# Making the low fp16 part of z on VectorE from SBUF in place of an fp32 copy in PSUM: a one-core scan and ternary-product kernel

## The chip, the cores and the metric

The kernel runs on one core of one Trainium2 chip. The metric is the device time of one execution in microseconds. A difference of less than about 0.5% (6.5 us) can't be told from no change for this kernel.

## The reference, cut to what matters

Input x has 2 sequences of 8192 rows with 512 features. The block first runs a gated scan, then a product with ternary weights:

```
x = x + layernorm( scan_block( layernorm(x) ) )
        # alpha = sigmoid(xn Wa + ba), u = xn WB + bB, h[t] = alpha[t] h[t-1] + u[t], y = h WC + bC + D x
x = x + layernorm( ffn( layernorm(x) ) )
        # xh = z @ H / sqrt(512), z = layernorm(x), H is the 512 x 512 Hadamard matrix
        # s = max|xh| / 7 by row, q = clip(round(xh / s), -8, 7) * s
        # ffn = q @ ternary(weight).T
```

This case is about z, the input of the Hadamard product.

## The kernel before, in words

The rows are cut into 128 tiles of 128 rows by 512 features. The loop runs over "beats" s = 0, 1, ..., and in beat s every engine works through a list of steps, each for another tile: tile t6 = s - 6 is in its scan, t10 = s - 10 has its first block's result added, t11 is in the butterflies, t12 is split and transposed, t13 is quantized, t14 multiplied with the ternary weights, t15 finished. There is no planner: each engine's order in a beat is written out by hand, and semaphores join the engines. One beat turns out one tile. The names below are those of the program; the profile cuts buffer numbers and digits off.

Hadamard step. H is a product of small factors. GpSimd makes the two outermost butterfly stages of x1 (tile `xt`, fp32, SBUF): L857 and L858 write the sum and the difference of halves to `w1`, L864 and L865 do the second stage into `w2` (fp32, SBUF, two buffers, a part of WC_raw; the profile calls it WC_raw). TensorE does the rest with a 128 x 128 sign matrix in fp16. So that fp16 loses nothing that matters, the scaled row z = w2 * r (r is the row's factor from the layer norm, `rs`) is split: z16[0] = fp16(z) and z16[1] = fp16(z - z16[0]). Before the change:

- ScalarE, L727, copies w2 * r in fp32 to the PSUM bank `TB`, and raises `zs_done`. It waits for `bf2_done` (w2 is there), `pows_done` (r is there) and `lo2_done` (TB was read for the tile before).
- ScalarE, L732, casts w2 * r to fp16 as z16[0], and raises `hi2_done`.
- VectorE, L400, subtracts: z16[1] = TB - z16[0], and raises `lo2_done`.
- SyncE then sends the DMA transpose of both parts to `zT`; TensorE, L603, multiplies it with the signs into the bank `XH`.
- GpSimd's second stage for tile t11 waits, before it overwrites a buffer of `w2`, until both readers of that buffer (`hi2_done`, `zs_done`) are through with the tile two back.

Order on VectorE in a beat (what this case needs of it): L375 (largest magnitude of XH), L379, L391 (the scan), L395, L400 (the low part of z), L403, L409 (evicts YY), L413, L417, L420, L425, L430, L434, L438, L443, L447 to L473 (small ones), L476 (output), L480 (x1, written to `xt`). L480 starts GpSimd's L857 in the next beat.

Order on GpSimd in a beat: L857, L858, L864, L865 (butterflies), L871 (`dx`, waits for VectorE's L409), L874 (low part of h), L878 (a power for t10), L846 (low part of n), L838 (powers). All of them read SBUF.

Order on TensorE: FF (L579), UU (L548, waits for VectorE's scan of the same beat), AL (L548), XH (L603), YY (L567).

Set-up work runs in the same lists in the first beats; VectorE's L304, L314 and L329 belong to it. L304 and L329 have the form `scalar_tensor_tensor` with both tensor inputs in SBUF, L304 with the types of the changed step (fp32 and fp16 in, fp16 out).

Of the kernel before, what the change touches and what calls it, by code (L numbers as in the profile page):

```python
# [21 lines left out]
ALU = mybir.AluOpType  # L22
ACT = mybir.ActivationFunctionType
# [23 lines left out]
def gated_scan_ternary_block(nc, x, Wa, ba, WB, bB, WC, bC, D, lw, lb, FW, ident, signs, out):  # L47
# [9 lines left out]
    XS, DXS, OS, SS = ROUND_BEATS, 8, 4, 16  # L57

    with ExitStack() as ctx:
        def sb(name, shape, dt=F32):  # L60
            return ctx.enter_context(nc.sbuf_tensor(name, shape, dt))

        def bank(name):
            return ctx.enter_context(nc.psum_tensor(name, [P, DM], F32))
# [27 lines left out]
        w2 = WC_raw[:, 2:4, :]  # L92
        w1 = sb("w1", [P, DM])
        z16 = sb("z16", [P, 2, 2, DM], F16)
# [17 lines left out]
        rs = sb("rs", [P, SS, 4])  # L112
# [30 lines left out]
        TB, AL, UU, XH, YY0, YY1, FF0, FF1 = [bank(n) for n in ("TB", "AL", "UU", "XH", "YY0", "YY1", "FF0", "FF1")]  # L143
        YY, FF = (YY0, YY1), (FF0, FF1)

        def state_bank(t):


            return YY1 if t < G and t % 2 else UU

        def turned(n):
# [15 lines left out]
         w_turned, w_hi, w_lo, wlb_done, sums_done, top_done, wc_hi, bias_cast, bias_scaled, diag_done, bnx_done, aggx_done, tx_done,  # L167
         pows_done, nbx_done, er_done, gr_done, n1_done, hi1_done, lo1_done, AL_done, U_done,
         sig_done, uev_done, scan_done, hhi_done, hlo_done, dx_done, Y_done, yev_done, bny_done, aggy_done,
         ty_done, powy_done, x1_done, shy_done, shifted_done, sqz_done, tz_done, zs_done, bf1_done,  # L170
         bf2_done, hi2_done, lo2_done, XH_done, amax_done, step_done, recip_done, q_done, q16_done, F_done,
         fev_done, bnf_done, aggf_done, tf_done, shf_done, shift_done, final_done) = [sem(n) for n in (
            "lw_loaded", "lb_loaded", "ident_loaded", "row_loaded", "d_loaded", "wc_loaded", "fw_loaded", "memset_done", "prep_v",
# [1 line left out]
            "wc_hi", "bias_cast", "bias_scaled", "diag_done", "bnx_done", "aggx_done", "tx_done", "pows_done", "nbx_done", "er_done", "gr_done",  # L175
            "n1_done", "hi1_done", "lo1_done", "AL_done", "U_done", "sig_done", "uev_done", "scan_done",
            "hhi_done", "hlo_done", "dx_done", "Y_done", "yev_done", "bny_done", "aggy_done", "ty_done",
            "powy_done", "x1_done", "shy_done", "shifted_done", "sqz_done", "tz_done",             "zs_done", "bf1_done", "bf2_done", "hi2_done", "lo2_done", "XH_done", "amax_done", "step_done",
            "recip_done", "q_done", "q16_done", "F_done", "fev_done", "bnf_done", "aggf_done", "tf_done", "shf_done",
            "shift_done", "final_done")]  # L180

        def wait(eng, s, count):

            if count > 0:
                eng.wait_ge(s, count)

        def live(tile):

            return 0 <= tile < TILES
# [19 lines left out]
        def _(dve):  # L209
# [161 lines left out]
            def beat(s):  # L371
                t1, t6, t9, t10, t11, t12, t13, t14, t15 = s - 1, s - 6, s - 9, s - 10, s - 11, s - 12, s - 13, s - 14, s - 15
# [23 lines left out]
                                            ALU.max, ALU.mult).then_inc(step_done, 1)  # L396
                if live(t12):
                    wait(dve, hi2_done, t12 + 1)
                    wait(dve, zs_done, t12 + 1)
                    nc.vector.tensor_tensor(z16[:, t12 % 2, 1, :], TB[:, :], z16[:, t12 % 2, 0, :], ALU.subtract).then_inc(lo2_done, 1)  # L400
                if live(t15):
                    wait(dve, pows_done, t15 + 14 + 1)
                    nc.vector.tensor_scalar(t_f[:, t15 % SS, :], mv_f[:, t15 % SS, 0:1], rs[:, (t15 + 14) % SS, 3:4], mv_x[:, t15 % SS, 0:1],  # L403
# [1 line left out]
                if live(t10):  # L405
# [4 lines left out]
                                                   in1=dx[:, t10 % DXS, :], op0=ALU.mult, op1=ALU.add).then_inc(yev_done, 1)  # L410
# [10 lines left out]
                if live(t14):  # L421
                    wait(dve, F_done, t14 + 1)
                    if live(t10):
                        wait(dve, bny_done, t10 + 1)
                    nc.vector.scalar_tensor_tensor(out=FF[t14 % 2][:, :], in0=FF[t14 % 2][:, :], scalar=qs[:, t14 % SS, :],  # L425
                                                   in1=swbc[:, :], op0=ALU.mult, op1=ALU.mult).then_inc(fev_done, 1)
# [47 lines left out]
                if live(t15):  # L474
                    wait(dve, shift_done, t15 + 1)
                    nc.vector.scalar_tensor_tensor(out=ob[:, t15 % OS, :], in0=FF[t15 % 2][:, :], scalar=rs[:, (t15 + 14) % SS, 3:4],  # L476
                                                   in1=ob[:, t15 % OS, :], op0=ALU.mult, op1=ALU.subtract).then_inc(final_done, 1)
                if live(t10):
                    wait(dve, shifted_done, t10 + 1)
                    nc.vector.scalar_tensor_tensor(out=xt[:, t10 % XS, :], in0=YY[t10 % 2][:, :], scalar=rs_y[:, t10 % SS, :],  # L480
                                                   in1=xt[:, t10 % XS, :], op0=ALU.mult, op1=ALU.subtract).then_inc(x1_done, 1)
                prepare(s)

            beats(dve, beat)


# [126 lines left out]
        def _(act):  # L613
# [107 lines left out]
            def beat(s):  # L721
                t1, t5, t6, t10, t11, t12, t13, t15 = s - 1, s - 5, s - 6, s - 10, s - 11, s - 12, s - 13, s - 15
                if live(t12):
                    wait(act, bf2_done, t12 + 1)
                    wait(act, pows_done, t12 + 11 + 1)
                    wait(act, lo2_done, t12)
                    nc.scalar.activation(TB[:, :], w2[:, t12 % 2, :], ACT.Copy, scale=rs[:, (t12 + 11) % SS, 2:3]).then_inc(zs_done, 1)  # L727
                if live(t12):
                    wait(act, bf2_done, t12 + 1)
                    wait(act, pows_done, t12 + 11 + 1)  # L730
                    wait(act, z_turned[t12 % 2], 16 * (t12 // 2))
                    nc.scalar.activation(z16[:, t12 % 2, 0, :], w2[:, t12 % 2, :], ACT.Copy, scale=rs[:, (t12 + 11) % SS, 2:3]).then_inc(hi2_done, 1)  # L732
                if live(t11):
                    wait(act, x1_done, t11 + 1)
                    nc.scalar.activation(YY[t11 % 2][:, :], xt[:, t11 % XS, :], ACT.Square, accum_out=ssz[:, t11 % SS, :]).then_inc(sqz_done, 1)
                if live(t6):
                    wait(act, scan_done, t6 + 1)
                    if t6 % G == 0:
                        wait(act, Y_done, t6 - G)
                    nc.scalar.activation(hT[:, (t6 // G) % 2, 0, t6 % G, :], hf[:, (t6 // G) % 2, t6 % G, :],  # L740
                                         ACT.Copy).then_inc(hhi_done, 1)
                if live(t15):
                    wait(act, shf_done, t15 + 1)
                    wait(act, stored[t15 % OS], 16 * (t15 // OS) + 16)
                    nc.scalar.activation(ob[:, t15 % OS, :], xt[:, t15 % XS, :], ACT.Identity, bias=t_f[:, t15 % SS, :], scale=-1.0).then_inc(shift_done, 1)  # L745
                if live(t13):
                    wait(act, recip_done, t13 + 1)
                    wait(act, q16_done, t13)
                    nc.scalar.activation(qm[:, :], XH[:, :], ACT.Copy, bias=ROUND, scale=qi[:, t13 % SS, :]).then_inc(q_done, 1)  # L749
                if live(t1):  # L750
                    wait(act, nbx_done, t1 + 1)
                    wait(act, lo1_done, t1 - 1)
                    wait(act, dx_done, t1 - 1)
                    nc.scalar.activation(n1[:, t1 % 2, :], xt[:, t1 % XS, :], ACT.Identity, bias=nb_x[:, t1 % SS, :],  # L754
                                         scale=rs[:, t1 % SS, 0:1]).then_inc(n1_done, 1)
                if live(t13):
                    wait(act, q_done, t13 + 1)
                    wait(act, F_done, t13 - 1)
                    nc.scalar.activation(q16[:, t13 % 2, :], qm[:, :], ACT.Copy, bias=-ROUND).then_inc(q16_done, 1)
                if live(t1):  # L760
                    wait(act, n1_done, t1 + 1)
                    if t1 % G == 0:
                        wait(act, AL_done, t1 - G)
                    wait(act, n_turned[t1 % 2], 16 * (t1 // 2))
                    nc.scalar.activation(n16[:, t1 % 2, 0, :], n1[:, t1 % 2, :], ACT.Copy).then_inc(hi1_done, 1)  # L765
                if live(t5):
                    wait(act, U_done, t5 + 1)
                    if t5 == 0:
                        act.wait_ge(prep_v, ready["su"])
                    nc.scalar.activation(state_bank(t5)[:, :], state_bank(t5)[:, :], ACT.Identity, bias=bu[:, t5 % G:t5 % G + 1],  # L770
                                         scale=su[:, t5 % G:t5 % G + 1]).then_inc(uev_done, 1)
                if live(t10):
                    wait(act, shy_done, t10 + 1)
                    nc.scalar.activation(xt[:, t10 % XS, :], xt[:, t10 % XS, :], ACT.Identity, bias=t_y[:, t10 % SS, :],  # L774
                                         scale=-1.0).then_inc(shifted_done, 1)
                if live(t5):
                    wait(act, AL_done, t5 + 1)
                    wait(act, scan_done, t5 - 1)
                    if t5 == 0:
                        act.wait_ge(prep_v, ready["ba"])  # L780
                    nc.scalar.activation(al[:, t5 % 2, :], AL[:, :], ACT.Sigmoid, bias=bap[:, t5 % G:t5 % G + 1],  # L781
                                         scale=saA[:, t5 % G:t5 % G + 1]).then_inc(sig_done, 1)
                prepare(s)
# [5 lines left out]
        def _(pool):  # L789
# [58 lines left out]
            def beat(s):  # L848
                t2, t6, t10, t11 = s - 2, s - 6, s - 10, s - 11
# [9 lines left out]
                if live(t11):  # L859
                    wait(pool, bf1_done, t11 + 1)  # L860
                    wait(pool, hi2_done, t11 - 1)
                    wait(pool, zs_done, t11 - 1)
                    (a0, a1), (o0, o1) = halves(w1[:, :], 2), halves(w2[:, t11 % 2, :], 2)
                    nc.gpsimd.tensor_tensor(o0, a0, a1, ALU.add)  # L864
                    nc.gpsimd.tensor_tensor(o1, a0, a1, ALU.subtract).then_inc(bf2_done, 1)  # L865
# [119 lines left out]
```

## Time and profile before

| | |
|---|---|
| median of 3 runs | 1307.02 us (1302.44, 1307.02, 1307.62) |
| the profiled execution | 1303.0 us, of which the span from the first to the last instruction is 1300.9 us |
| busy in the span | PE 1212.8 us (93%), DVE 1191.8 (92%), POOL 1034.6 (80%), ACT 1020.9 (78%) |
| the chain that ended last | PE 88%, DVE 3%, issue 3%, ACT 2%, POOL 2%, DMA 2% |
| L727, ACT, TB<-WC_raw | 128 instructions, 683 ns each, 87.4 us busy |
| L732, ACT, z<-WC_raw | 128 instructions, 710 ns each |
| L400, DVE, z<-TB,z | 128 instructions, 682 ns each, 87.3 us busy |

PE is TensorE's matmuls, PEld its weight loads, DVE is VectorE, ACT ScalarE, POOL GpSimd. Times in rows are us unless marked ns. Two instructions of one engine can overlap by some hundredths of a us in the records, so start-to-start distances say more than durations. The span has a head (weights and first tiles, to about 138 us), a long steady stretch, and a tail from about 1190 us in which loads, and later projections, have run out.

### The profile page before, as it was taken

Reading aid. Unit: us, or ns where it says so; the run is one execution under the profiler, and the core shown is the slowest. Engines: PE = TensorE matmul, PEld = TensorE weight load, DVE = VectorE, ACT = ScalarE, POOL = GpSimd, SP = SyncE. Lnnn points to the kernel's source line nnn. Section 1 sums busy time; section 2 is a strip of 40 time slices with the busy share of each in tenths; the row PEclk is TensorE's granted clock in tenths of the full one; section 3 lists DMA queues with packets and bytes.
Section 4 is the critical chain, followed back from the end, with each engine's and each line's share of the span. In section 5 each row is a group of like instructions: output and inputs, shape, how many; then the busy total and the mean of one; then the engine's idle time right before and its main releaser. Section 6 shows DMA issues by size and latency. Waiting matters only on the chain.

```text
span 1300.9 us, 22509 instructions
## 1 busy us (share of the span) xinstructions
PE 1212.8 (93%) x6278; PEld 583.8 (45%) x6344; DVE 1191.8 (92%) x3266; ACT 1020.9 (78%) x1715; POOL 1034.6 (80%) x1189
## 2 busy tenths in 40 slices
PE   1858999999999999999999999999999999999963
PEld 1424444444444444444444444444444444444421
DVE  5566899999999999999999999999999999999886
ACT  3745888888888888888888888888888888888664
POOL 5477888888888888888888888888888888888652
PEclk8879999999999999999999999999999999999995
DMA  8222556666665665655656666566556565655233
GB/s 253 58 49 61 102 123 134 123 133 124 132 123 134 124 132 124 133 124 132 123 133 123 133 124 133 124 132 124 133 124 132 123 133 122 134 121 119 74 81 89
DMA packets 381612, 157.83 MB, mean 121 GB/s; under 512 B 346032, under 2 KB 346160, under 8 KB 381488
## 3 DMA queue, kind: packets, MB, share of 16 engines
q1 hardware_dynamic: 381488, 156.41, 55.7%
q8 instruction: 50, 0.82, 0.3%
q14 instruction: 74, 0.61, 0.2%
HBM read 38.90 MB, written 33.55 MB: 56 GB/s over the span
## 4 chain that ended last, share of the span: by engine, by line
PE 88%; DVE 3%; issue 3%; ACT 2%; POOL 2%; DMA 2%; SPq 0%; POOLq 0%; ACTq 0%; DVEq 0%
PE YY L567 25%; PE UU L548 25%; PE AL L548 24%; PE FF L579 8%; PE XH L603 4%; PE YY L562 1%; POOL rs L838 1%; DMA zT<-z 0%; DMA qT<-q 0%; POOL dx L871 0%; DMA cols<-in_L_attn_ln_w_dram 0%; POOL n L846 0%; DVE YY L409 0%; ACT n L754 0%; DVE hf L391 0%
## 5 line engine op out<-in xcount | busy, mean ns | idle before, releaser
L548 PE MATMUL UU<-nT,WBT 128*128 128x512 f16 x1512 | 352.3, 383 | 21.7 <-DVE hf L391 19.9
L567 PE MATMUL YY<-WCT,hT 128*128 128x512 f16 x1536 | 354.1, 380 | 3.5
L548 PE MATMUL AL<-nT,WaT 128*128 128x512 f16 x1536 | 352.4, 379 | 0.0
L871 POOL TENSOR_TENSOR dx<-n,Dbc 128x512 f32<-128x512 f32 x128 | 162.6, 1270 | 105.3 <-DVE YY L409 98.5
L548 PEld LDWEIGHTS UU<-nT,WBT 128*128 128x128 f16 x1512 | 148.8, 99 | 204.8 <-DVE hf L391 22.2
L548 PEld LDWEIGHTS AL<-nT,WaT 128*128 128x128 f16 x1536 | 150.3, 98 | 181.2
L567 PEld LDWEIGHTS YY<-WCT,hT 128*128 128x128 f16 x1536 | 150.7, 98 | 167.8 <-issue 2.3
L838 POOL TENSOR_TENSOR rs<-ve,pw 128x4 f32<-128x4 f32 x142 | 144.1, 1015 | 66.9 <-DVE ve L473 60.2
L774 ACT ACTIVATE xt<-xt,t_y 128x512 f32<-128x512 f32 x128 | 92.4, 722 | 102.0 <-DVE t_y L465 101.8
L846 POOL TENSOR_TENSOR n<-n 128x512 f16<-128x512 f32 x128 | 149.8, 1171 | 8.2 <-ACT n L765 8.2
L874 POOL TENSOR_TENSOR hT<-hf,hT 128x512 f16<-128x512 f32 x128 | 148.3, 1159 | 6.0 <-ACT hT L740 6.0
L391 DVE TENSOR_TENSOR_SCAN hf<-al,hf,UU 128x512 f32<-128x512 f32 x120 | 152.6, 1271 | 0.0
L579 PE MATMUL FF<-ternT,qT 128*128 128x512 f16 x512 | 134.8, 387 | 5.8 <-DMA qT<-q 5.0
L781 ACT ACTIVATE al<-AL,cols 128x512 f32<-128x512 f32 x128 | 99.3, 776 | 45.3 <-PE AL L548 45.0
L857 POOL TENSOR_TENSOR w<-xt 128x256 f32<-128x256 f32 x128 | 93.2, 728 | 40.7 <-DVE xt L480 40.7
L745 ACT ACTIVATE ob<-xt,t_f 128x512 f32<-128x512 f32 x128 | 92.4, 722 | 33.9 <-DVE t_f L403 33.6
L749 ACT ACTIVATE qm<-XH,qi 128x512 f32<-128x512 f32 x128 | 87.9, 687 | 33.3 <-DVE qi L417 33.3
L425 DVE SCALAR_TENSOR_TENSOR FF<-FF,qs,swbc 128x512 f32<-128x512 f32 x128 | 97.1, 758 | 16.7 <-PE FF L579 3.4
L754 ACT ACTIVATE n<-xt,nb_x,rs 128x512 f32<-128x512 f32 x128 | 102.7, 803 | 6.0 <-POOL dx L871 5.1
L770 ACT ACTIVATE UU<-UU,cols 128x512 f32<-128x512 f32 x126 | 94.3, 748 | 10.4 <-PE UU L548 10.4
L480 DVE SCALAR_TENSOR_TENSOR xt<-YY,rs_y,xt 128x512 f32<-128x512 f32 x128 | 96.1, 751 | 6.2 <-ACT xt L774 4.8
L864 POOL TENSOR_TENSOR WC_raw<-w 128x256 f32<-128x256 f32 x128 | 92.9, 726 | 10.0
(147 smaller groups left out, 2129.5 us busy)
## 6 DMA issues: line engine op xcount, KB each, us to landing
xt<-in_L_attn_x_dram SPq DMA_DIRECT2D x128, 256.0 KB, 3.3
out_dram<-ob SPq DMA_DIRECT2D x128, 256.0 KB, 3.3
nT<-n SPq DMA_TRANSPOSE x128, 3.1
zT<-z SPq DMA_TRANSPOSE x128, 3.0
qT<-q SPq DMA_TRANSPOSE x128, 2.4
hf<-in_L_attn_W_B_w_dram SPq DMA_DIRECT2D x4, 256.0 KB, 5.1
hf<-in_L_attn_W_alpha_w_dram SPq DMA_DIRECT2D x4, 256.0 KB, 5.8
WC_raw<-in_L_attn_W_C_w_dram SPq DMA_DIRECT2D x1, 1024.0 KB, 8.2
```

Source lines behind the costliest of these rows:

```text
L391: nc.vector.tensor_tensor_scan(hf[:, (t6 // G) % 2, t6 % G, :], al[:, t6 % 2, :], state_bank(t6)[:, :], start, ALU.mult, ALU.add).then_inc ...
L425: nc.vector.scalar_tensor_tensor(out=FF[t14 % 2][:, :], in0=FF[t14 % 2][:, :], scalar=qs[:, t14 % SS, :], in1=swbc[:, :], op0=ALU.mult, op ...
L480: nc.vector.scalar_tensor_tensor(out=xt[:, t10 % XS, :], in0=YY[t10 % 2][:, :], scalar=rs_y[:, t10 % SS, :], in1=xt[:, t10 % XS, :], op0=A ...
L548: last = nc.tensor.matmul(bk[:, :], WT[:, wh, c, (a % G) * P:(a % G + 1) * P], nT[:, i_par, nh, c, :], start=p == 0 and c == 0, stop=p == ...
L567: last = nc.tensor.matmul(YY[n % 2][:, :], hT[:, par, hh, c, i * P:(i + 1) * P], WCT[:, wh, c, :], start=False, stop=c == C - 1 and hh == 1)
L579: last = nc.tensor.matmul(FF[t14 % 2][:, :], qT[:, t14 % 2, c * P:(c + 1) * P], ternT[:, c, :], start=c == 0, stop=c == C - 1)
L754: nc.scalar.activation(n1[:, t1 % 2, :], xt[:, t1 % XS, :], ACT.Identity, bias=nb_x[:, t1 % SS, :], scale=rs[:, t1 % SS, 0:1]).then_inc(n1 ...
L781: nc.scalar.activation(al[:, t5 % 2, :], AL[:, :], ACT.Sigmoid, bias=bap[:, t5 % G:t5 % G + 1], scale=saA[:, t5 % G:t5 % G + 1]).then_inc( ...
L838: nc.gpsimd.tensor_tensor(rs[:, s % SS, :], ve[:, s % SS, :], pw[:, 0:4], ALU.pow).then_inc(pows_done, 1)
L846: nc.gpsimd.tensor_tensor(n16[:, t1 % 2, 1, :], n1[:, t1 % 2, :], n16[:, t1 % 2, 0, :], ALU.subtract).then_inc(lo1_done, 1)
L871: nc.gpsimd.tensor_tensor(dx[:, t2 % DXS, :], n1[:, t2 % 2, :], Dbc[:, :], ALU.mult).then_inc(dx_done, 1)
L874: nc.gpsimd.tensor_tensor(hT[:, (t6 // G) % 2, 1, t6 % G, :], hf[:, (t6 // G) % 2, t6 % G, :], hT[:, (t6 // G) % 2, 0, t6 % G, :], ALU.sub ...
```

## The change

The PSUM copy goes. VectorE makes the low part in one instruction from w2 in SBUF: z16[1] = w2 * r - z16[0]. `zs_done` goes with the copy, and GpSimd's second butterfly stage waits for `lo2_done` in its place. Nothing else moves in any engine's list.

```
 VectorE, tile t12:
                     wait(dve, hi2_done, t12 + 1)
-                    wait(dve, zs_done, t12 + 1)
-                    nc.vector.tensor_tensor(z16[:, t12 % 2, 1, :], TB[:, :], z16[:, t12 % 2, 0, :], ALU.subtract).then_inc(lo2_done, 1)
+                    nc.vector.scalar_tensor_tensor(out=z16[:, t12 % 2, 1, :], in0=w2[:, t12 % 2, :], scalar=rs[:, (t12 + 11) % SS, 2:3],
+                                                   in1=z16[:, t12 % 2, 0, :], op0=ALU.mult, op1=ALU.subtract).then_inc(lo2_done, 1)
 ScalarE:
-                if live(t12):
-                    wait(act, bf2_done, t12 + 1)
-                    wait(act, pows_done, t12 + 11 + 1)
-                    wait(act, lo2_done, t12)
-                    nc.scalar.activation(TB[:, :], w2[:, t12 % 2, :], ACT.Copy, scale=rs[:, (t12 + 11) % SS, 2:3]).then_inc(zs_done, 1)
 GpSimd, before the second butterfly stage of t11:
                     wait(pool, hi2_done, t11 - 1)
-                    wait(pool, zs_done, t11 - 1)
+                    wait(pool, lo2_done, t11 - 1)
```

## Rows read from the trace of the kernel before

**Rows 1.** Busy us (instructions) by stretch: PE, PEld, DVE, ACT, POOL; clock, DMA share, GB/s.

```profile
600.00:700.00 100.00, 99.68 (x524) 48.06 (x529) 97.09 (x271) 82.92 (x140) 84.12 (x97) 1.00 0.62 130
```

**Rows 2.** Chain that ended last, in 600 to 640 us, by line.

```profile
by line: PE AL L548 31.3%; PE YY L567 27.7%; PE UU L548 25.9%; PE FF L579 8.6%; PE XH L603 5.6%; PE YY L562 1.1%; issue 0.4%
```

**Rows 3.** Timeline, beat from 313.69: start, us, engine, line, out<-in, [idle before <-releaser].

```profile
313.69 0.75 DVE L480 SCALAR_TENSOR_TENSOR xt<-YY,rs_y,xt 128x512 f32<-128x512 f32 x1
313.80 0.61 PE L603 MATMUL XH<-S,zT 128*128 128x128 f16 x8
314.45 0.69 DVE L375 TENSOR_REDUCE amx<-XH 128x1 f32<-128x512 f32 x1
315.18 1.27 DVE L391 TENSOR_TENSOR_SCAN hf<-al,hf,UU 128x512 f32<-128x512 f32 x1
316.41 0.68 DVE L400 TENSOR_TENSOR z<-TB,z 128x512 f16<-128x512 f32 x1
317.92 2.75 PE L548 MATMUL UU<-nT,WBT 128*128 128x512 f16 x12
322.99 0.75 DVE L480 SCALAR_TENSOR_TENSOR xt<-YY,rs_y,xt 128x512 f32<-128x512 f32 x1
```

**Rows 4.** Timeline of VectorE and GpSimd, beat from 156.81.

```profile
156.81 0.75 DVE L480 SCALAR_TENSOR_TENSOR xt<-YY,rs_y,xt 128x512 f32<-128x512 f32 x1
157.48 0.68 DVE L375 TENSOR_REDUCE amx<-XH 128x1 f32<-128x512 f32 x1
159.13 0.72 POOL L864 TENSOR_TENSOR WC_raw<-w 128x256 f32<-128x256 f32 x1
159.43 0.68 DVE L400 TENSOR_TENSOR z<-TB,z 128x512 f16<-128x512 f32 x1
159.81 0.72 POOL L865 TENSOR_TENSOR WC_raw<-w 128x256 f32<-128x256 f32 x1
160.03 0.27 DVE L403 TENSOR_SCALAR t_f<-mv_f,rs,mv_x 128x1 f32<-128x1 f32 x1
161.10 1.27 POOL L871 TENSOR_TENSOR dx<-n,Dbc 128x512 f32<-128x512 f32 x1 [0.57 <-DVE YY L409]
165.93 0.75 DVE L480 SCALAR_TENSOR_TENSOR xt<-YY,rs_y,xt 128x512 f32<-128x512 f32 x1
```

**Rows 5.** Timeline of VectorE: L480 at the two ends of the steady stretch.

```profile
138.57 0.75 DVE L480 SCALAR_TENSOR_TENSOR xt<-YY,rs_y,xt 128x512 f32<-128x512 f32 x1 [0.67 <-ACT xt L774]
...
1187.50 0.75 DVE L480 SCALAR_TENSOR_TENSOR xt<-YY,rs_y,xt 128x512 f32<-128x512 f32 x1
```

**Rows 6.** Timeline of VectorE and GpSimd in the head, 96 to 99 us.

```profile
96.71 0.78 POOL L864 TENSOR_TENSOR WC_raw<-w 128x256 f32<-128x256 f32 x1
96.95 1.09 DVE L329 SCALAR_TENSOR_TENSOR FW_raw<-FW_raw,cols,ob 128x512 f32<-128x512 f32 x1
97.45 1.17 POOL L865 TENSOR_TENSOR WC_raw<-w 128x256 f32<-128x256 f32 x1
```

**Rows 7.** Line L329: duration in ns, least, median, most; first and last start.

```profile
L329 DVE SCALAR_TENSOR_TENSOR FW_raw<-FW_raw,cols,ob x4: 752/1094/1097, 83.1 to 106.5; 128x512 f32<-128x512 f32 x4
```

**Rows 8.** Timeline of VectorE and GpSimd in the head, 71 to 76 us.

```profile
71.59 3.07 DVE L304 SCALAR_TENSOR_TENSOR WCT<-xt,one,WCT 128x2048 f16<-128x2048 f32 x1
72.73 2.94 POOL L846 TENSOR_TENSOR n<-n 128x512 f16<-128x512 f32 x1 [0.21 <-ACT n L765]
```

**Rows 9.** Timeline of VectorE, a late L443 in the steady stretch.

```profile
265.32 0.70 DVE L443 BATCH_NORM_STATS2 st_f<-FF 128x6 f32<-128x512 f32 x1 [0.46 <-DVE st_x L438]
```

**Rows 10.** Timeline in the head, 110 to 113 us.

```profile
110.72 0.69 ACT L727 ACTIVATE TB<-WC_raw,rs 128x512 f32<-128x512 f32 x1
...
112.09 0.69 DVE L400 TENSOR_TENSOR z<-TB,z 128x512 f16<-128x512 f32 x1 [3.09 <-ACT z L732]
```

**Rows 11.** Timeline in the tail, 1251 to 1252 us.

```profile
1251.39 0.73 POOL L858 TENSOR_TENSOR w<-xt 128x256 f32<-128x256 f32 x1
1251.82 0.69 DVE L400 TENSOR_TENSOR z<-TB,z 128x512 f16<-128x512 f32 x1 [0.40 <-ACT z L732]
```

More of the change, by code:

```diff
@@ L169, in gated_scan_ternary_block @@
          sig_done, uev_done, scan_done, hhi_done, hlo_done, dx_done, Y_done, yev_done, bny_done, aggy_done,
-         ty_done, powy_done, x1_done, shy_done, shifted_done, sqz_done, tz_done, zs_done, bf1_done,
+         ty_done, powy_done, x1_done, shy_done, shifted_done, sqz_done, tz_done, bf1_done,
          bf2_done, hi2_done, lo2_done, XH_done, amax_done, step_done, recip_done, q_done, q16_done, F_done,
@@ L177, in gated_scan_ternary_block @@
             "hhi_done", "hlo_done", "dx_done", "Y_done", "yev_done", "bny_done", "aggy_done", "ty_done",
-            "powy_done", "x1_done", "shy_done", "shifted_done", "sqz_done", "tz_done",             "zs_done", "bf1_done", "bf2_done", "hi2_done", "lo2_done", "XH_done", "amax_done", "step_done",
+            "powy_done", "x1_done", "shy_done", "shifted_done", "sqz_done", "tz_done",             "bf1_done", "bf2_done", "hi2_done", "lo2_done", "XH_done", "amax_done", "step_done",
             "recip_done", "q_done", "q16_done", "F_done", "fev_done", "bnf_done", "aggf_done", "tf_done", "shf_done",
```

## The prediction

> **What bounds the kernel now.** I read the busy times of a steady stretch first. TensorE works 99.68 of 100 us at the full granted clock of 1.00, VectorE 97.09; ScalarE (82.92) and GpSimd (84.12) have room [rows 1]. The chain of waits agrees: in 40 us it is TensorE alone [rows 2]. So taking 128 x 683 ns = 87 us of copies from ScalarE gives nothing in the steady stretch. But VectorE is only some 2.6 us in 100 behind, and the change turns its instruction into another. Hence the question: how much longer may VectorE's beat get?
>
> Two beats in the timeline answer it. In the first, L480 starts at 313.69 and 322.99, a beat of 9.30. XH ends at 313.80 + 0.61 = 314.41, and L375, which reads XH, starts at 314.45: VectorE waits there for TensorE, 0.76 after L480 started [rows 3]. In the second, VectorE is behind TensorE and waits for it nowhere: L375 starts 157.48 - 156.81 = 0.67 after L480, and the beat takes 165.93 - 156.81 = 9.12 [rows 4]. This is VectorE's own beat. **VectorE's slack is 9.30 - 9.12 = 0.18 us a beat**; what the changed step costs beyond that is paid in every beat.
>
> **The changed step, worked out.** Before, L400 reads TB from PSUM and z16[0] from SBUF. The new instruction reads both w2 and z16[0] from SBUF while GpSimd, which reads SBUF too, is in the middle of its butterflies. No steady instruction of VectorE reads two tiles from SBUF; the set-up has some. L329 (two fp32 inputs in SBUF) takes 752 ns at best but 1094 at the median [rows 7]. One long case shows why: L329 is issued at 96.95, 0.24 after GpSimd's L864 began; it ends at 98.04. GpSimd's next, L865, is issued at 97.45 and takes 1.17 instead of the 0.72 of the steady beat [rows 4, 6]. L864 was to end at 96.71 + 0.78 = 97.49, so VectorE's instruction ended 0.55 after it: with its 0.75 of work it got its data 0.20 before the end of L864's record. Then L865 ended at 98.62, 0.58 after VectorE. They took turns: VectorE waited for the GpSimd instruction under way, the next GpSimd instruction waited for VectorE. The set-up's L304, with exactly the new step's types, shows the same on GpSimd's side: L846, begun under it, takes 2.94 [rows 8], ending at 75.67, 1.01 after L304's end at 74.66.
>
> Now the same pair in the steady beat. VectorE asks at 159.43 (where L400 stands); L864 began at 159.13 and ends at 159.85 [rows 4]. So this is the case at 96.95 again, line for line on GpSimd. The new instruction ends 0.55 after L864: 160.40. The next on VectorE starts some 0.08 before the end of a long one (L480: 0.75 long, followed after 0.67), so L403 starts at 160.32 instead of 160.03. **Cost: +0.29 a beat**, of which 0.07 is the longer instruction (0.75 for 0.68) and the rest the wait. It can't be dodged by coming earlier: GpSimd's butterflies start from L480, as VectorE's beat does, so both move together.
>
> VectorE's beat becomes 9.12 + 0.29 = 9.41, longer than TensorE's 9.30. The bound changes engine.
>
> **The sum.** From L480 at 138.57 to L480 at 1187.50 there are 113 beats in 1048.9 us [rows 5]. After: 113 x 9.41 = 1063.3, **+14.4**. Further terms:
>
> - Now and then VectorE stands still by itself, as before L443 at 265.32, 0.46 instead of 0.11, some 0.35 too much [rows 9]. Seven beats of the stretch have such a stop, of 9.41 to 9.66 us; together they exceed 9.30 by 1.8. Before, the slack took this back in the next two beats; with none left it stays: **+1.8**.
> - TensorE runs ahead until it waits for the scan. Before, the scan ends at 315.18 + 1.27 = 316.45 and UU starts at 317.92, 1.47 later [rows 3]. That lead is spent in the five beats from 1187 in which loads have ended and VectorE is the shorter one again: **-1.5**.
> - In the head L400 waits for ScalarE, the copy's 0.69 being in front of the cast [rows 10]. With the copy gone three such beats start up to 0.69 - 0.07 earlier, not all of it on the path: **-1.5** (0 to -1.9).
> - In the tail L400 waits 0.40 for ScalarE [rows 11], five such beats. The new instruction can go 0.4 earlier, but then meets L858 at 1251.39: if VectorE is first, -0.33 a beat; if L858 is, the new step ends 0.55 after 1252.12, and L403 starts some 0.2 late. Ends +1.0 and -1.7; I take **-0.4**, the middle.
>
> Costed at nothing: GpSimd's L865, 0.45 later, hidden by the 0.57 that GpSimd waits for L409 before L871 [rows 4] (L409 itself moves by 0.29, so the cover even grows); without the cover, L878 and VectorE's L465 would be late. GpSimd's wait on the low part in place of the copy concerns a tile two back, finished nearly a beat earlier. The zT transpose on SyncE's queue is issued 0.29 later, about 0.9 after the scan's end; XH, which needs it, stands behind UU and AL, which start at the scan's end and take some 2.6 us each [rows 3], so 4 us are left for it to land; the transposes behind it on the queue are sent later in the beat than that, each when its own data is there.
>
> Sum: 14.4 + 1.8 - 1.5 - 1.5 - 0.4 = **+12.8 us**. The profiled execution took 1303.0, so 1315.8. Its four known times lie in two groups (1302.44 and 1303.0, 1307.02 and 1307.62); the median of the runs is in the upper one. I add half of the distance, 2 us: **1318 us**, 0.8% slower than 1307.02.
>
> The Trainium skill, page "SBUF — State Buffer", section "Who interferes with whom", says that a VectorE instruction with two SBUF inputs contends with a GpSimd instruction that reads SBUF, and that the second to come is blocked fully until the first has finished. The rows agree on who waits, but VectorE got in 0.20 before the end of L864's record. By the page's words the step would end 0.75 after 159.85; that is the second rival below.
>
> **Bounds of the step.** Below: no wait, and 0.75 - 0.68 = +0.07, or nothing if an SBUF source makes it no longer than L400. Above: VectorE misses its turn, and waits for L865 as well: L865 ends at 160.53, the step at 161.08, L403 at 161.00, +0.97. I take the case at 96.95, which is the nearest row: same GpSimd line, same distance, back-to-back GpSimd work.
>
> **Rivals.**
>
> 1. *The step finds SBUF free, TensorE stays the bound (not slower).* Place: between L395 and L403. Price: +0.07, beat 9.19, under 9.30, so the steady stretch keeps its length; head and tail give back 1.5 to 3.6. Time 1300 to 1306. It decides as long as the cost stays under the slack of 0.18. For: 752 ns was seen once, beside a running GpSimd power instruction on 4 columns. Against: each of the three L329 issued beside a 256-column butterfly took 1.09 or more. 12%.
> 2. *The GpSimd instruction holds to its recorded end.* L403 0.20 later than I say: +0.49, beat 9.61, 113 x 9.61 = 1085.9, +37.0; with the other terms +35.4, 1338 to 1342. For: records of GpSimd are rough. Against: three cases of L329 and L304 end as with 0.20. 8%.
> 3. *VectorE misses its turn to L865.* +0.97, beat 10.09, 113 x 10.09 = 1140.2, +91; about 1395. Against: in each back-to-back case of the head VectorE came between. 4%.
> 4. *The lead, the head and the tail outweigh the steady cost, or more than 0.5% is gained.* Needs all of -1.5 and -1.9 and -1.7 and a beat at or under 9.30; even so -5.1, which does not reach 6.5. 3%.
>
> The forecast has 73%. Its own range is 1310 to 1328: 0.05 a beat either way is 6 us, the two groups of runs another 2. For 8 in 10 the range goes to rival 2: **1307 to 1341**. Slower by over 0.5%: most of the forecast, rivals 2 and 3: 0.82. Within 0.5%: rival 1 and the forecast's low edge: 0.15. Faster: 0.03.
>
> **What would show it.** The new line on VectorE at a mean near 0.95 to 1.0 us (752 would be rival 1, 1.2 rival 2, 1.7 rival 3). GpSimd's L865 near 1.2 instead of 0.72. Beats of 9.41 in the steady stretch; VectorE near 99% busy, TensorE at about 98.5%, waiting for the scan before UU; L375 0.67 after L480 in every beat. ScalarE's busy time 87 us less. The prediction is wrong if L864 no longer runs when VectorE asks, which a shift of 0.3 between the two engines would do, or if VectorE's beat of 9.12 hides a wait for TensorE that I took for its own work.

## The result, and the profile after

The changed kernel took 1316.32 us (median of 5 runs, 1315.40 to 1317.59), beside 1302.83 us for the kernel before (5 runs, 1302.35 to 1307.62). The ratio is 1.0092, 95% interval 1.0070 to 1.0114: slower by 0.9%. The profiled execution has a span of 1315.8 us, 14.9 more than before.

The page of the changed kernel: busy time by engine, then the chain that ended last, by engine.

```profile
PE 1230.1 (93%) x6344; PEld 576.4 (44%) x6344; DVE 1210.7 (92%) x3266; ACT 940.4 (71%) x1587; POOL 1090.8 (83%) x1189
...
PE 52%; DVE 27%; issue 10%; POOL 6%; DMA 2%; ACT 2%; SPq 0%; DVEq 0%; POOLq 0%; ACTq 0%
```

ScalarE lost 80 us of work and the span grew all the same. VectorE and GpSimd do the same number of instructions and are busy 19 and 56 us longer. TensorE's share of the chain, 88% before, is 52% now; VectorE's went from 3 to 27%.

The busy times of the changed kernel in the stretch that [rows 1] shows of before:

```profile
600.00:700.00 100.00, 99.42 (x518) 46.57 (x516) 97.09 (x263) 75.40 (x129) 88.09 (x97) 1.00 0.60 130
```

This view hides the change of bound: TensorE still shows 99.42. A matmul's record is 379 ns long in both kernels, but the twelve of UU take 2.75 together, so they start some 0.22 apart and each record runs on into the next. A short wait then leaves no gap: in the beat below UU starts at 602.38, before FF's records end at 602.44, and yet it starts 0.97 after FF, where it started 0.87 after it in the kernel before (605.22 and 606.09). The counts of 524 and 518 matmuls don't show it either, since some records are missing from the trace of the kernel before (6278 of 6344 are there). The waits tell what bounds it. The waits of TensorE's weight loads for VectorE's scan (us in total, times, longest), first in the changed kernel:

```profile
PEld UU L548 <- DVE hf L391: 70.7, 109, 19.6
```

and in the kernel before:

```profile
PEld UU L548 <- DVE hf L391: 22.2, 4, 17.8
```

UU's loads wait for the scan 109 times in place of 4. One beat of the changed kernel shows the whole exchange (timeline; start, us, engine, line), with the two ends of the steady stretch, to stand beside [rows 3 to 5]:

```profile
138.02 0.75 DVE L480 SCALAR_TENSOR_TENSOR xt<-YY,rs_y,xt 128x512 f32<-128x512 f32 x1 [0.67 <-ACT xt L769]
...
599.66 0.75 DVE L480 SCALAR_TENSOR_TENSOR xt<-YY,rs_y,xt 128x512 f32<-128x512 f32 x1
600.33 0.68 DVE L375 TENSOR_REDUCE amx<-XH 128x1 f32<-128x512 f32 x1
601.05 1.27 DVE L391 TENSOR_TENSOR_SCAN hf<-al,hf,UU 128x512 f32<-128x512 f32 x1
601.41 1.03 PE L579 MATMUL FF<-ternT,qT 128*128 128x512 f16 x4
601.98 0.73 POOL L859 TENSOR_TENSOR WC_raw<-w 128x256 f32<-128x256 f32 x1
602.28 0.98 DVE L399 SCALAR_TENSOR_TENSOR z<-WC_raw,rs,z 128x512 f16<-128x512 f32 x1
602.38 2.76 PE L548 MATMUL UU<-nT,WBT 128*128 128x512 f16 x12
602.66 1.18 POOL L860 TENSOR_TENSOR WC_raw<-w 128x256 f32<-128x256 f32 x1
603.18 0.26 DVE L403 TENSOR_SCALAR t_f<-mv_f,rs,mv_x 128x1 f32<-128x1 f32 x1
604.25 1.27 POOL L866 TENSOR_TENSOR dx<-n,Dbc 128x512 f32<-128x512 f32 x1 [0.41 <-DVE YY L409]
...
609.08 0.75 DVE L480 SCALAR_TENSOR_TENSOR xt<-YY,rs_y,xt 128x512 f32<-128x512 f32 x1
...
1202.68 0.75 DVE L480 SCALAR_TENSOR_TENSOR xt<-YY,rs_y,xt 128x512 f32<-128x512 f32 x1
```

The low part (L399) is issued 0.30 us after GpSimd's butterfly L859 began. That butterfly ends at 602.71 and the low part at 603.26, 0.55 later: it had to wait. GpSimd's next, L860, is issued under it and takes 1.18 instead of 0.72. L403 comes 0.90 after the low part's start, where it came 0.60 after it in [rows 4]. L375 follows L480 by 0.67, so VectorE no longer waits for TensorE, and UU starts at 602.38, just after the scan ends (601.05 + 1.27 = 602.32). The beat is 609.08 - 599.66 = 9.42, and the 113 beats take 1202.68 - 138.02 = 1064.66 us, 15.73 more than before. The groups of the low part and of the two butterflies (busy, mean ns | idle before) show that nearly every tile pays (the low part's shortest, 0.74, are in the tail):

```profile
L399 DVE SCALAR_TENSOR_TENSOR z<-WC_raw,rs,z 128x512 f16<-128x512 f32 x128 | 123.4, 964 | 5.6 <-ACT z L727 5.6
...
L860 POOL TENSOR_TENSOR WC_raw<-w 128x256 f32<-128x256 f32 x128 | 145.7, 1138 | 0.0
L859 POOL TENSOR_TENSOR WC_raw<-w 128x256 f32<-128x256 f32 x128 | 92.9, 726 | 10.0
```

### The profile page after: what moved, and what is told of

Same layout as the page of the kernel before. It is cut to its first block, busy times and chain, and to the rows that moved or that the text cites. A ratio compares the mean times of both kernels' runs of the same rounds, so it can differ in the third digit from the quotient of the medians.

```text
span 1315.8 us, 22191 instructions
## 1 busy us (share of the span) xinstructions
PE 1230.1 (93%) x6344; PEld 576.4 (44%) x6344; DVE 1210.7 (92%) x3266; ACT 940.4 (71%) x1587; POOL 1090.8 (83%) x1189
## 4 chain that ended last, share of the span: by engine, by line
PE 52%; DVE 27%; issue 10%; POOL 6%; DMA 2%; ACT 2%; SPq 0%; DVEq 0%; POOLq 0%; ACTq 0%
PE UU L548 15%; PE YY L567 14%; PE AL L548 14%; PE FF L579 5%; POOL rs L833 4%; DVE z L399 4%; DVE YY L409 3%; DVE st_f L443 3%; DVE amx L375 3%; PE XH L603 3%; DVE st_y L420 2%; DVE st_x L438 2%; PE YY L562 1%; DVE gr L452 1%; DVE ve_y L434 1%
## 5 line engine op out<-in xcount | busy, mean ns | idle before, releaser
L548 PEld LDWEIGHTS UU<-nT,WBT 128*128 128x128 f16 x1512 | 140.1, 98 | 227.2 <-DVE hf L391 70.7
L866 POOL TENSOR_TENSOR dx<-n,Dbc 128x512 f32<-128x512 f32 x128 | 162.9, 1273 | 70.4 <-DVE YY L409 63.2
L735 ACT ACTIVATE hT<-hf 128x512 f16<-128x512 f32 x128 | 80.6, 630 | 102.5 <-DVE hf L391 102.5
L860 POOL TENSOR_TENSOR WC_raw<-w 128x256 f32<-128x256 f32 x128 | 145.7, 1138 | 0.0
L399 DVE SCALAR_TENSOR_TENSOR z<-WC_raw,rs,z 128x512 f16<-128x512 f32 x128 | 123.4, 964 | 5.6 <-ACT z L727 5.6
```

The source lines that it names most:

```text
L399: nc.vector.scalar_tensor_tensor(out=z16[:, t12 % 2, 1, :], in0=w2[:, t12 % 2, :], scalar=rs[:, (t12 + 11) % SS, 2:3], in1=z16[:, t12 % 2, ...
L548: last = nc.tensor.matmul(bk[:, :], WT[:, wh, c, (a % G) * P:(a % G + 1) * P], nT[:, i_par, nh, c, :], start=p == 0 and c == 0, stop=p == ...
L866: nc.gpsimd.tensor_tensor(dx[:, t2 % DXS, :], n1[:, t2 % 2, :], Dbc[:, :], ALU.mult).then_inc(dx_done, 1)
```

## The experiments

For each kernel the span is cut at VectorE's writes of x1 to `xt` (L480 in most of them): the first one, the one at the start of the steady stretch, and the one 113 beats later. All numbers are us.

| kernel | first write | head from there | 113 beats | rest | span |
|---|---|---|---|---|---|
| before | 93.77 | 44.80 | 1048.93 | 113.40 | 1300.9 |
| changed | 94.26 | 43.76 | 1064.66 | 113.12 | 1315.8 |
| e1_form_psum | 95.13 | 44.77 | 1048.93 | 113.87 | 1302.7 |
| e2_place_sbuf | 94.84 | 44.85 | 1066.42 | 114.29 | 1320.4 |
| e3_after_yy | 94.59 | 42.73 | 1050.73 | 121.35 | 1309.4 |
| e4_halves | 94.35 | 44.02 | 1133.67 | 115.76 | 1387.8 |
| e5_no_copy | 95.26 | 44.24 | 1049.45 | 113.15 | 1302.1 |
| e6_move_only | 93.08 | 44.86 | 1050.11 | 121.85 | 1309.9 |
| e7_split_place | 93.40 | 42.87 | 1050.70 | 110.63 | 1297.6 |
| e8_one_more_wait | 95.86 | 43.75 | 1066.09 | 112.50 | 1318.2 |

The first column varies between 93.1 and 95.9 from one profiled execution to the next, also where the work before it is the same.

**The instruction's form alone.** VectorE's new instruction, but from the PSUM bank; ScalarE's copy stays.

```
-  VectorE: tensor_tensor(z16[1], TB, z16[0], subtract)
+  VectorE: scalar_tensor_tensor(z16[1], TB, rs, z16[0], mult, subtract)
-  ScalarE: activation(TB, w2, Copy, scale=rs)
+  ScalarE: activation(TB, w2, Copy)
```

> The changed kernel's instruction form with its first input left in PSUM: ScalarE copies w2 unscaled into the bank, VectorE's scalar_tensor_tensor reads the bank and z16[0]. Theory (two SBUF inputs take turns with GpSimd's reads): no wait; the low part takes about 0.74 us, VectorE's own beat is 9.12 + 0.06 = 9.18, TensorE stays the bound at 9.30 a beat, 1301 to 1305 us, and GpSimd's L865 step stays at 0.72. Rival (the form of the instruction itself costs 0.97 us): beats of 9.42 and about 1316 us.

Measured: 1303.59 us against 1303.90, ratio 0.9996 (0.9987 to 1.0006). A beat early in the steady stretch, timeline of this kernel:

```profile
151.40 0.73 POOL L865 TENSOR_TENSOR WC_raw<-w 128x256 f32<-128x256 f32 x1
151.70 0.74 DVE L400 SCALAR_TENSOR_TENSOR z<-TB,rs,z 128x512 f16<-128x512 f32 x1
152.08 0.73 POOL L866 TENSOR_TENSOR WC_raw<-w 128x256 f32<-128x256 f32 x1
152.36 0.27 DVE L404 TENSOR_SCALAR t_f<-mv_f,rs,mv_x 128x1 f32<-128x1 f32 x1
```

The low part begins 0.30 after the butterfly, as in the changed kernel, and nobody waits: 0.74 on VectorE, 0.73 on GpSimd. The form costs 0.06, which makes VectorE's own beat 9.18, as it is measured where VectorE is behind (L481 at 149.08 and at 158.26). The slack of 0.18 covers it, and the beat that TensorE sets stays at 9.30.

**The place alone.** ScalarE's copy goes to a tile in SBUF, and VectorE's old instruction reads it there.

```
+  zs = sb("zs", [P, DM])
-  VectorE: tensor_tensor(z16[1], TB, z16[0], subtract)
+  VectorE: tensor_tensor(z16[1], zs, z16[0], subtract)
-  ScalarE: activation(TB, w2, Copy, scale=rs)
+  ScalarE: activation(zs, w2, Copy, scale=rs)
```

> The kernel before with one thing changed: ScalarE's fp32 copy goes into an SBUF tile instead of the PSUM bank; VectorE's instruction stays tensor_tensor. Theory: it now has two SBUF inputs and waits for GpSimd's first second-stage butterfly; it ends 0.55 - 0.07 after that, so it takes about 0.90 us instead of 0.68, the butterfly behind it 1.11 instead of 0.73; VectorE's beat 9.12 + 0.22 = 9.34, 1306 to 1310 us. Rival (form of the instruction): 0.68 us, beats of 9.30, 1301 to 1305 us.

Measured: 1322.71 us, ratio 1.0134 (1.0118 to 1.0150). Timeline of this kernel, steady stretch:

```profile
604.43 0.73 POOL L865 TENSOR_TENSOR WC_raw<-w 128x256 f32<-128x256 f32 x1
604.73 0.98 DVE L401 TENSOR_TENSOR z<-zs,z 128x512 f16<-128x512 f32 x1
605.11 1.18 POOL L866 TENSOR_TENSOR WC_raw<-w 128x256 f32<-128x256 f32 x1
605.63 0.26 DVE L404 TENSOR_SCALAR t_f<-mv_f,rs,mv_x 128x1 f32<-128x1 f32 x1
```

This is the changed kernel's exchange, to the hundredth, with the old instruction: the second SBUF operand makes the cost, whichever instruction reads it. I had expected 0.90, 1.11 and beats of 9.34, since the old instruction is 0.06 shorter by itself; it was 0.98, 1.18 and 9.42. Once it has waited, the shorter instruction is no shorter. So the 1306 to 1310 us that I expected were missed too. It is 6.4 us above the changed kernel; the profiled spans differ by 4.6, of which 1.8 are VectorE's stops (below) and 1.1 lie in the head, where ScalarE's copy is still made.

**More turns.** The changed kernel, its low part cut into two instructions of 256 columns.

```
+  for h in range(2):
+      scalar_tensor_tensor(z16[1][half h], w2[half h], rs, z16[0][half h], mult, subtract)
```

> The changed kernel with the low part in two instructions of 256 columns. Theory of turns by whole instructions: the first half (0.48 us of work) ends 0.48 after the first butterfly lets go, then the second butterfly gets its turn, and the second half waits for it: low part ends 0.59 later than in the changed kernel, beats of 10.0, about 1380 us. Rival (VectorE keeps its place once it has it): only the fixed part of a second instruction, some 0.2, beats of 9.64, about 1340 us. Rival (the two share a bandwidth and both just run slower): the same 0.2, and no half above 0.65 us.

Measured: 1389.79 us, ratio 1.0649 (1.0633 to 1.0665), beats of 10.02. Timeline of this kernel (the two halves are one row):

```profile
602.23 0.72 POOL L862 TENSOR_TENSOR WC_raw<-w 128x256 f32<-128x256 f32 x1
602.53 1.57 DVE L401 SCALAR_TENSOR_TENSOR z<-WC_raw,rs,z 128x256 f16<-128x256 f32 x2
602.91 0.91 POOL L863 TENSOR_TENSOR WC_raw<-w 128x256 f32<-128x256 f32 x1
604.02 0.26 DVE L406 TENSOR_SCALAR t_f<-mv_f,rs,mv_x 128x1 f32<-128x1 f32 x1
```

The same columns in two instructions cost 0.60 us a beat more. The second butterfly gets in between the halves: it ends at 603.82, and the second half ends at 604.10. So the two engines take turns once an instruction, and shorter pieces are worse here, not better.

**Another place in VectorE's order.** The changed kernel, its low part behind the eviction of YY.

```
 L395 step
-  low part of z (from w2)
 t_f, YY eviction
+  low part of z (from w2)
```

> The changed kernel with the low part moved two places down in VectorE's list, behind the YY eviction, where GpSimd has done its butterflies and waits for that eviction. Theory: VectorE comes first there, so the wait goes to GpSimd, which has room: the low part takes 0.75 to 0.82 us, GpSimd's dx step about 1.6 instead of 1.27, both butterflies of the second stage 0.73; VectorE's own beat 9.19 to 9.26, under TensorE's 9.30, and the time comes back to 1300 to 1304 us. Rival (longer wherever it stands): 0.97 us, beats of 9.42, about 1316 us. Second rival (the wait is the same with the dx step): dx first, the low part over 1.3 us, 1330 us and more.

Measured: 1311.30 us, ratio 1.0057 (1.0041 to 1.0072). Timeline of this kernel:

```profile
602.41 0.75 DVE L480 SCALAR_TENSOR_TENSOR xt<-YY,rs_y,xt 128x512 f32<-128x512 f32 x1
...
605.42 0.73 POOL L860 TENSOR_TENSOR WC_raw<-w 128x256 f32<-128x256 f32 x1
605.98 0.74 DVE L409 SCALAR_TENSOR_TENSOR z<-WC_raw,rs,z 128x512 f16<-128x512 f32 x1
606.22 1.64 POOL L866 TENSOR_TENSOR dx<-n,Dbc 128x512 f32<-128x512 f32 x1
...
611.71 0.75 DVE L480 SCALAR_TENSOR_TENSOR xt<-YY,rs_y,xt 128x512 f32<-128x512 f32 x1
...
1252.44 0.61 PE L603 MATMUL XH<-S,zT 128*128 128x128 f16 x8 [3.79 <-DMA zT<-z]
```

Here VectorE reaches the low part 0.17 before L860's recorded end, and takes 0.74; GpSimd's `dx`, issued 0.24 after it, waits instead (1.64 for 1.27). The beat is back at 9.30: the wait was moved to the engine with room. The stretch of 113 beats gave back 13.93 us, but the rest grew by 8.2 over the changed kernel's, and the total stayed 0.6% above before, not at the 1300 to 1304 us that I had expected. In the tail XH waits for the turned z in each beat (3.79 in the row above), because z is finished later.

**Whether that loss is the order's.** The kernel before, with PSUM copy and old instruction, and only the order changed in the same way.

```
 L395 step
-  low part of z (from TB)
 t_f, YY eviction
+  low part of z (from TB)
```

> This is the kernel before, its copy and its low part from PSUM kept, with the low part alone moved behind the eviction of YY in VectorE's order. My theory of the 8 us by which the run with the low part behind the eviction stayed slower: the later order sends z later, and the tail's beats wait for the turned z. Then this kernel keeps 9.30 us a beat in the steady stretch and loses 6 to 8 us in the tail: 1309 to 1312 us. Rival (the tail lost its time to GpSimd's longer dx, 1.64 us beside the low part from SBUF): with the low part from PSUM dx stays at 1.27 us and the total at 1301 to 1304 us.

Measured: 1313.10 us against 1305.37, ratio 1.0061 (1.0048 to 1.0074). `dx` stays at 1.27 here, and the rest is 121.85 all the same. So the order alone makes the tail's loss, and `dx` has no part in it. XH's waits in this kernel's tail, the first two that meet it:

```profile
1242.04 1.01 PE L603 MATMUL XH<-S,zT 128*128 128x128 f16 x8 [3.72 <-DMA zT<-z]
...
1252.39 1.01 PE L603 MATMUL XH<-S,zT 128*128 128x128 f16 x8 [4.50 <-DMA zT<-z]
```

and the corresponding ones in the kernel before:

```profile
1240.46 0.61 PE L603 MATMUL XH<-S,zT 128*128 128x128 f16 x8 [2.10 <-DMA zT<-z]
...
1248.18 0.61 PE L603 MATMUL XH<-S,zT 128*128 128x128 f16 x8 [2.94 <-DMA zT<-z]
```

TensorE's granted clock in the tail differs between these executions too (one YY takes 2.75, or up to 4.67 in e3_after_yy), so how much of the 8 us is the later z and how much the lower clock isn't split here.

**Both places.** The changed kernel, its low part behind the eviction while tiles still come in, and at its old place in the tail.

```
-  if live(t12):
+  if live(t12) and s >= TILES:
       low part of z (from w2)
   ... t_f, YY eviction
+  if live(t12) and s < TILES:
+      low part of z (from w2)
```

> This is the changed kernel with the low part behind the eviction of YY as long as tiles still come in, and at its old place, ahead of the shift's step, in the tail. My theory: a beat of 9.30 us in the steady stretch, since GpSimd has no second butterfly under way there, and a tail like that of the changed kernel, 113 us from the last steady beat on: 1301 to 1305 us in all, no different from before. Rival (the tail's loss comes from the steady stretch's later z, which shifts the phase of all that follows): it stays at 1309 to 1312 us.

Measured: 1302.44 us against 1305.37, ratio 0.9979 (0.9970 to 0.9988): 1.1% faster than the changed kernel by the two ratios. Beside the kernel before it is 0.2% faster, less than the 0.5% under which this kernel's times can't be told apart. Timeline of this kernel, a steady beat and the ends of the stretch:

```profile
136.27 0.75 DVE L484 SCALAR_TENSOR_TENSOR xt<-YY,rs_y,xt 128x512 f32<-128x512 f32 x1 [0.67 <-ACT xt L773]
...
604.33 0.73 POOL L864 TENSOR_TENSOR WC_raw<-w 128x256 f32<-128x256 f32 x1
604.90 0.74 DVE L413 SCALAR_TENSOR_TENSOR z<-WC_raw,rs,z 128x512 f16<-128x512 f32 x1
605.13 1.63 POOL L870 TENSOR_TENSOR dx<-n,Dbc 128x512 f32<-128x512 f32 x1
...
1186.97 0.75 DVE L484 SCALAR_TENSOR_TENSOR xt<-YY,rs_y,xt 128x512 f32<-128x512 f32 x1
```

The beat is 9.30, and the tail's loss is gone. A second butterfly does run when the low part starts, but it is 0.16 before its recorded end, and the low part takes 0.74. Of the 3.3 us by which its span is shorter than that of before, 0.4 lie before the first write, 1.9 in the head and 2.8 in the rest; the steady stretch takes 1.8 back, since nearly all its beats are of 9.30 where the kernel before began with some of 9.12.

**The removed copy by itself.** The kernel before with ScalarE's copy made for the first tile only.

```
-  ScalarE: if live(t12):   activation(TB, w2, Copy, scale=rs)
+  ScalarE: if t12 == 0:    activation(TB, w2, Copy, scale=rs)
```

> This is the kernel before with ScalarE's fp32 copy made for the first tile only; for the other tiles the low part is made from that first copy, so it is left out what is right in them. It prices the removed copy by itself. My theory: ScalarE's copy lies beside other work, so the steady stretch stays at 9.30 us a beat and only the head and tail, where the low part waited for that copy, can give something: 0 to 2 us, 1300 to 1304 us in all. Rival (ScalarE is on the path that sets the end, so that the changed kernel's loss hides a larger gain): more than 6 us faster, under 1297 us.

Measured: 1302.18 us against 1305.37, ratio 0.9978 (0.9967 to 0.9990). The low part of the later tiles is made from the first tile's copy, and ScalarE's wait for `lo2_done` goes with the copies. The beat is 9.30 as before, so the rival, ScalarE on the path, falls. The gain is 3.2 us by the medians, where I expected 0 to 2, and under the 0.5% that can be told apart; the profiled execution shows 0.6 of it in the head and 0.3 in the rest, and began the first beat 1.5 later than the profile of before, so that where the remainder lies isn't settled. 87 us of ScalarE's work were worth that much.

**VectorE's stops.** The kernel before has seven beats in which VectorE stands still by itself; [rows 9] is one of them. In the changed kernel none of the seven is left. This kernel adds one wait to VectorE's list in each beat, for something already implied.

```
   wait(dve, hi2_done, t12 + 1)
+  wait(dve, bf2_done, t12 + 1)
   low part of z (from w2)
```

> This is the changed kernel with one more wait in VectorE's list in each beat, ahead of the low part: for the second butterflies' end, which the wait beside it already implies, so it holds nothing up. It asks why the changed kernel shows none of the seven stops of VectorE that the kernel before has. In the traces so far all six kernels with the old number of instructions in VectorE's list stop in the same seven beats, and the three with one wait fewer in each beat have no stop there. My theory: the stops belong to the position in VectorE's list. Then they are back in the same seven beats, of 9.57 to 9.77 us instead of 9.42, none is given back in the next beats, and the total is some 1.7 us over the changed kernel's: the steady stretch 1066.4 us in place of 1064.66. Rival (the stops went with ScalarE's copy, or with the new timing): no stop, and the steady stretch at 1064.7 us. The wait itself may add 0 to 0.06 us a beat where no stop is, which would show as a beat of up to 9.48.

Measured: 1320.43 us, ratio 1.0125 (1.0107 to 1.0143). VectorE's timeline of this kernel around the beat to which [rows 9] belongs:

```profile
262.28 0.75 DVE L481 SCALAR_TENSOR_TENSOR xt<-YY,rs_y,xt 128x512 f32<-128x512 f32 x1
...
268.67 0.69 DVE L439 BATCH_NORM_STATS2 st_x<-xt 128x6 f32<-128x512 f32 x1
269.81 0.70 DVE L444 BATCH_NORM_STATS2 st_f<-FF 128x6 f32<-128x512 f32 x1 [0.46 <-DVE st_x L439]
...
272.05 0.75 DVE L481 SCALAR_TENSOR_TENSOR xt<-YY,rs_y,xt 128x512 f32<-128x512 f32 x1
```

The same stop of 0.46, ahead of the same instruction (L443 in the kernel before) and in the same beat, which takes 9.77. All seven are back in their old beats (9.54 to 9.79, together 1.72 above 9.42); no other beat of the stretch is more than 0.06 from 9.42, so the wait itself holds nothing up there. The 113 beats took 1066.09, for 1066.4 expected. So the stops come with the position in VectorE's list, not with the data, the copy or the time. The traces give the positions: counted from 0 with the semaphore instructions, the instructions that start late are number 575, 703, 1599, 2623, 3007, 3647 and 3775 of VectorE's, in each of the seven kernels that have the stops, and all the distances are multiples of 128. A beat of these kernels has 33 instructions of VectorE, so each step of 128 comes to another place in the beat, and only some places show a stop. The changed kernel, e3_after_yy and e7_split_place have 32 in a beat, so each step comes to the same place, a semaphore wait in every fourth beat, and no stop shows. The medians differ by 4.1 us instead of 1.7. The profiled spans differ by 2.4, of which 1.6 lie before the first write and 1.4 in the 113 beats, with 0.6 back in the rest; the remainder of the medians' difference isn't explained, though in the tail this kernel's low part waits where the changed kernel's doesn't (see the tail, below).

## Why the prediction was right

The forecast of 1318 us (own range 1310 to 1328) met 1316.32. It was 0.8% over the median of three runs of the kernel before; the ratio measured is 0.9%. The mechanism of its main term, the step, is what the runs show. That the total is met within 2 us is partly luck. The 2 us were added for two groups of times, and the 23 times of the kernel before beside e5_no_copy lie all over 1301.7 to 1307.3 and show no such groups; and the 1.8 for the stops, which didn't come, stood against a step and a tail that were put too low. Its terms against the two profiles, in us:

| term | forecast | measured |
|---|---|---|
| beats at the new length | +14.4 | +15.7 |
| VectorE's stops no longer taken back | +1.8 | 0 |
| TensorE's lead spent after 1187 | -1.5 | -1.5 |
| head | -1.5 | -1.0, and +0.5 before it |
| tail | -0.4 | +1.2 |
| sum | +12.8 | +14.9 |

**The step.** VectorE was to get in and finish 0.55 after the end of the butterfly under way, as in the case at 96.95 of the head, at 0.97 from issue; it ends 0.55 after it and takes 0.98. GpSimd's next was to take near 1.2; it takes 1.18. The shift of L403 was forecast at 0.29 and is 0.30, the beat 9.42 for 9.41: that hundredth, 113 times, is nearly all of the 1.3 us by which this term was low. Form and place taken apart show that the place makes the loss: with the old instruction it is there (e2_place_sbuf), with the new one from PSUM it isn't (e1_form_psum). With another order it is gone while both operands stay in SBUF (e3_after_yy, e7_split_place), so it is the meeting with GpSimd that costs, not the reading. The Trainium skill, page "SBUF — State Buffer", section "Who interferes with whom", calls the ports that VectorE and GpSimd share an exclusive lock. The runs agree that the second to come waits; but if it started only after the first one's recorded end, the step would end 0.75 after L859, and it ended 0.55 after it. So VectorE's record and the butterfly's overlap by 0.2 without a wait, as they do where the low part starts 0.17 and 0.16 before a butterfly's recorded end and takes 0.74 (e3_after_yy, e7_split_place). The measurement decides.

**The slack.** That only what exceeds 0.18 a beat is paid is borne out from below, by the 0.06 of e1_form_psum that cost nothing, and from above by e4_halves: L406 comes 604.02 - 602.53 = 1.49 after the low part's start, 0.89 more than in [rows 4], and 9.12 + 0.89 = 10.01, for the 10.02 measured.

**What was costed at nothing.** GpSimd's later butterfly is covered as forecast: L866 still waits 0.41 for the eviction of YY, where it was 0.57 [rows 4].

**The lead.** From the write at 1202.68 to the sixth after it, at 1256.06, it is 53.38; in the kernel before, from 1187.50 to 1242.36, 54.86. That is the -1.5.

**The stops: this step failed.** I took them for something that VectorE does now and then, whatever it runs, and charged 1.8 for what the slack no longer takes back (1.7 by the starts in the trace). The charge is right where there are stops: e2_place_sbuf, with the same beat of 9.42 and the old number of waits, has all seven, and its 113 beats take 1066.42, 1.76 more than the changed kernel's. But the change also takes a wait out of VectorE's list, and with it the seven stops went; e8_one_more_wait brought them back by a wait alone. The measured term is 0. That the positions lie multiples of 128 instructions apart is shown above; what VectorE does there, no run here shows. The profile lists DMA queues of kind "instruction", so the loading of instructions is a candidate, not more.

**The head.** From ScalarE's L683 to the low part's start it is 112.01 - 110.28 = 1.73, 0.61 less than before (L683 at 109.75, the low part at 112.09 [rows 10]), as forecast for one beat. From the first write to the steady stretch the kernel gains 1.04 (e8_one_more_wait, with the same instructions in the head: 1.05). That lies inside the bounds of 0 to -1.9; in this execution the first write came 0.49 later, which isn't the change's.

**The tail.** VectorE comes first at the meeting, as the better of the two ends supposed. Timeline of the changed kernel's tail, in the place of [rows 11]:

```profile
1257.51 0.74 DVE L399 SCALAR_TENSOR_TENSOR z<-WC_raw,rs,z 128x512 f16<-128x512 f32 x1
1257.57 1.27 POOL L853 TENSOR_TENSOR w<-xt 128x256 f32<-128x256 f32 x1
...
1259.48 0.76 DVE L409 SCALAR_TENSOR_TENSOR YY<-YY,gr,dx 128x512 f32<-128x512 f32 x1 [1.04 <-PE YY L567]
```

The low part no longer waits for ScalarE and takes 0.74; GpSimd's L853 waits (1.27). What it won is lost 1.3 us later, where VectorE waits 1.04 for YY. TensorE's timeline of the changed kernel shows why:

```profile
1255.54 3.90 PE L567 MATMUL YY<-WCT,hT 128*128 128x512 f16 x12
...
1270.92 4.73 PE L567 MATMUL YY<-WCT,hT 128*128 128x512 f16 x12
```

YY takes 2.75 at the full clock. From 1250 to 1260 us the mean granted clock was 0.83 and from 1270 to 1280 it was 0.75, a mean of stretches at 2.4 and at 1.2 GHz; ahead of these two, XH had waited 2.31 and 3.94 for the turned z. In the kernel before one YY of the tail is that long (4.44), here two. From the sixth write to the end the changed kernel took 59.74 us and the kernel before 58.54. But e7_split_place, with the same instructions in that part and VectorE first in each of its beats too, took 56.45 (from 1241.15). So +1.2 isn't shown to be a price of the change, and the term of -0.4 is smaller than what single executions differ by; why the clock falls where it does stays open.

That VectorE comes first here is a matter of hundredths. Timeline of e8_one_more_wait's tail, where the added wait lets the low part start a hundredth later:

```profile
1268.35 1.32 DVE L400 SCALAR_TENSOR_TENSOR z<-WC_raw,rs,z 128x512 f16<-128x512 f32 x1
1268.40 0.72 POOL L854 TENSOR_TENSOR w<-xt 128x256 f32<-128x256 f32 x1
```

The low part starts 0.05 before the butterfly and still waits for it, to 0.55 after its end: the worse of the two ends that the prediction set. By the starts in the traces the low part is 0.059 to 0.063 us ahead in the ten beats in which it goes first (five of the changed kernel, five of e7_split_place), and 0.049 to 0.057 in the five of e8_one_more_wait in which it waits. The prediction couldn't tell between its two ends, and the middle that it took is neither. e8_one_more_wait's part after the sixth write took 59.01 (from 1259.19) all the same, with one long YY in place of two.

**What the windows were to show.** VectorE near 99% and TensorE at 98.5% was wrong: they show 97.09 and 99.42, TensorE's because its records cover short waits. That the bound had changed was right, but it is read from the waits and from L375 0.67 after L480, not from the shares. ScalarE's busy time fell by 80 us, not 87.

**The rivals.** SBUF found free: out by 0.98 for 0.75. The recorded end held to: out, since the beat is 9.42 and not 9.61. The missed turn: out in every beat of the steady stretch. That lead, head and tail outweigh the steady cost: lead and head gave 2.5 us in the changed kernel, and the kernels that keep the beat of 9.30 without the copy gained about 3 in all (e5_no_copy, e7_split_place), against 15.7.

## What to carry to other kernels

When an operand moves from PSUM to SBUF, look at what GpSimd runs at the moment the instruction is issued, not only at its own duration; the slack of the engine's own beat says how much of the wait is free. Where the wait is too long, move the instruction to a moment at which the other engine is the one that can wait, and look at the tail separately, which may want another order: e7_split_place does both and takes the loss of 0.9% away (0.2% faster than before, which is too little to count).

## What the runs showed of the hardware

- A shared wait levels durations: alone, the subtraction from SBUF takes 0.69 (e2_place_sbuf's last tile) and the fused one 0.74 (the changed kernel's tail), but both take 0.98 when issued 0.30 after a butterfly began.
- VectorE with two SBUF operands and GpSimd alternate by whole instructions: cut in two, the low part lets a 256-column butterfly in between, and takes 1.57 in place of 0.98.
- An earlier start by a few hundredths doesn't make VectorE the first: 0.05 ahead of the butterfly it waited, 0.06 ahead it went first.
- VectorE stops for 0.1 to 0.4 us at fixed positions of its instruction list, multiples of 128 instructions apart: the same seven beats in seven kernels with 33 instructions of VectorE in a beat, none of them in three kernels with 32.
